# One PSUM pool of wide buffers for scores and maxima, and one reduce for the maxima of two heads

## The chip, the cores and the metric

The kernel runs on the 8 cores of one Trainium2 chip. Each core computes one element of the batch by itself, and nothing passes between cores. The metric is the device time of one execution in microseconds, that of the slowest core. In this text PE is TensorE, DVE is VectorE, ACT is ScalarE, POOL is GpSimd and SP is the engine that issues the DMAs.

## What is computed

For each of 8 elements a state x of 256 x 128 passes through four blocks. The first mixes experts by a router and reads the context by a softmax; the second and third are transformer blocks with attention of 16 heads of 8 columns, over x itself (256 keys) and over the context (1601 keys, masked once); the last is attention over the context again. In short:

```python
def mha(x, ctx, wq, bq, wk, bk, wv, bv, wo, bo, mask=None):
    q = (x @ wq + bq).reshape(Bq, Nq, H, HD)
    k = (ctx @ wk + bk).reshape(Bq, Nk, H, HD)
    v = (ctx @ wv + bv).reshape(Bq, Nk, H, HD)
    scores = jnp.einsum('bqhd,bkhd->bhqk', q, k) / np.sqrt(HD)
    if mask is not None:
        scores = jnp.where(mask[:, None, None, :].astype(bool), scores, -jnp.inf)
    attn = jax.nn.softmax(scores.astype(jnp.float32), axis=-1).astype(scores.dtype)
    out = jnp.einsum('bhqk,bkhd->bqhd', attn, v).reshape(Bq, Nq, D)
    return out @ wo + bo

x = _L0_xcond_ref(x, cond_1024, ctx_1024, ...)
x = _L1_xcond_ref(x, cond_1024, ctx_1024, ...)
x = _L2_xcond_ref(x, cond_1024, ctx_1024, mask_BxS2_ik0, ...)
x = _L3_xcond_ref(x, ctx_1024, cond_1024, ...)
return x
```

## The kernel before

*Stages.* A first block (`proto_...` steps) projects the context, mixes the experts and stores the keys of unit 1 to HBM, from where they come back as stacks of rows. Then come five units of attention: 0 and 2 over x itself, 1, 3 and 4 over the context, with an MLP behind units 1 and 3. A unit has four jobs, written (unit, s, g): a half s of the 256 queries, and a group g of eight heads, held as four pairs of heads.

*One job over the context.* Softmax takes the true maximum of each query and head out of the exponent, so the maxima come first. A `max` step is one matmul of one head of a pair (`par`) against 401 keys into a ring bank (L1034), and one DVE reduce of it into `chunk_max` (L1492); a job has 4 x 4 x 2 = 32 of these. `neg` makes the negated maxima on DVE (L1394 to L1396), transposes them on PE (L1049), and ACT copies them twice into `q_stack` (L1281), where they are a further row of the queries. Then follow 13 tiles of 128 keys. `scores` is four matmuls of 256 columns into a two-bank buffer (L1056), keys in rows, four pairs in columns; ACT takes the exp of all 1024 columns into `probs` (L1288), and `values` is sixteen matmuls into `ob` (L1077). `take` has ACT copy `ob` (L1293). Behind a half, a chain of small steps follows: `spread` (L1089; DVE L1524, L1525), `o_turn` (L1096), `project` (L1103), the norm, `turn` (L824), `query` (L997), and the stack of the next queries (L782; ACT L1264).

*Self units.* A job has two tiles of keys and four `self_max` steps, each of two matmuls of 256 columns (L1043) and one reduce of 512 (L1498).

*PSUM.* It has eight banks of 512 floats a partition. `st` is two buffers of two banks, taken in turn by the steps in TURN_STEPS, all of them read by ACT: scores, stacks, hidden and the context's projections. `ring` is three banks, taken in turn by all other steps, maxima among them, some read by DVE and some by ACT (RING_READER). `ob` is one bank. A step waits for the reading of the step that had its buffer before it:

```python
def turn(step):
    return st[:, TURN_AT[step] % 2, :]

def bank(step):
    return ring[:, RING_AT[step] % RING_BANKS, :]
```

*Order.* `plan()` writes one list of steps, and each engine goes through its own parts of it in that order; PE never passes a step that waits. The maxima of the next job are dealt out between the tiles of the running job: each tile has two slots with half of SHARE (three maxima a tile), and a chain step counts as so many maxima (AS_MAXIMA). Where the next job can't be prepared in time, at the start of units 1 and 3, the kernel waits with maxima and nothing to score (WAITED_MAXIMA a slot, besides what the slot gives).

## Time and profile before

| | us |
|---|---|
| three runs | 558.99, 569.81, 574.34 |
| median of them | 569.81 |
| span of the profiled execution (core 4, the slowest) | 557.7 |
| the eight cores' spans in it | 546.7 to 557.7 |
| PE, DVE, ACT, POOL busy in it | 444.0, 321.8, 306.7, 87.4 |

The profiled execution is one more execution, so its time is not one of the three; its span goes from the first to the last instruction of a core, and what lies around a span in a timed run is not in it. Busy time of PE and its weight loads (PEld) overlap. A row such as "L1056 PE MATMUL st<-q_stack,k_stack" names the line of the kernel, the engine, the operation and the tiles that it writes and reads, without the number of the buffer.

### The profile page before, as it was taken

The numbers are of one execution on the slowest core, as the hardware profiler recorded it, in microseconds if no ns is written. First come the engines' busy times: TensorE is split into PE (matmuls) and PEld (weight loads), VectorE is DVE, ScalarE is ACT, GpSimd is POOL, SyncE is SP. The second block draws the span as 40 slices with busy tenths as digits, with TensorE's granted clock in tenths as the row PEclk, the third lists the DMA queues.
The fourth block names the chain that finished last, engine by engine and source line by source line (L and its number), as shares of the span: only waits on it lengthen the run. The fifth ranks groups of instructions, "written<-read, shape, count | busy, mean of one in ns | idle before, by whom it ended". The sixth has DMA issues, their size and how long they took to land.

```text
span 557.7 us, 12291 instructions; the slowest of 8 cores (546.7 to 557.7 us)
## 1 busy us (share of the span) xinstructions
PE 444.0 (80%) x4866; PEld 288.5 (52%) x4866; DVE 321.8 (58%) x825; ACT 306.7 (55%) x428; POOL 87.4 (16%) x143
## 2 busy tenths in 40 slices
PE   0899796677678888788747768798897889888986
PEld 0557675545434545555435446455564556555554
DVE  4273356653486868631135438678885587668810
ACT  0331335555225666668525554566568766866585
POOL 5634006630000042220000000600002002200000
PEclk9999877968678999979856689899999999999999
DMA  7950000455100004450000000055500000000000
GB/s 196 321 173 0 1 0 1 122 61 71 17 0 2 2 1 121 74 109 26 1 2 0 2 1 1 10 128 68 65 2 3 1 1 2 1 2 2 7 2 6
DMA packets 7783, 22.41 MB, mean 40 GB/s; under 512 B 926, under 2 KB 3551, under 8 KB 7154
## 3 DMA queue, kind: packets, MB, share of 16 engines
q1 hardware_dynamic: 7728, 21.62, 17.8%
q8 instruction: 41, 0.67, 0.5%
q14 instruction: 14, 0.11, 0.1%
HBM read 17.79 MB, written 3.82 MB: 39 GB/s over the span
## 4 chain that ended last, share of the span: by engine, by line
PE 57%; DVE 12%; ACT 10%; DMA 10%; issue 6%; POOL 4%; SPq 1%; ACTq 0%
PE ob L1077 14%; PE ring L1034 12%; PE st L1056 11%; DMA k_stack<-k_scratch 6%; DVE chunk_max L1492 5%; PE st L782 5%; ACT probs L1288 3%; DMA ctx_rows<-in_ctx 2%; PE st L808 2%; PE ring L782 2%; PE st L816 1%; ACT q_stack L1281 1%; PE ob L921 1%; PE st L799 1%; PE ring L844 1%
## 5 line engine op out<-in xcount | busy, mean ns | idle before, releaser
L1492 DVE TENSOR_REDUCE chunk_max<-ring 128x1 f32<-128x401 f32 (+1 forms) x384 | 197.5, 567 | 60.9 <-PE ring L1034 55.3
L1288 ACT ACTIVATE probs<-st 128x1024 f32<-128x1024 f32 (+1 forms) x172 | 174.3, 1023 | 69.1 <-PE st L1056 67.8
L1034 PE MATMUL ring<-k_stack,q_stack 128*128 128x401 bf16 (+1 forms) x384 | 111.8, 345 | 14.3 <-DMA k_stack<-k_scratch 5.4
L1077 PE MATMUL ob<-probs,v_ones 128*16 128x128 f32 (+1 forms) x2752 | 112.9, 284 | 9.3 <-ACT probs L1288 4.4
L1056 PE MATMUL st<-q_stack,k_stack 128*128 128x256 bf16 (+1 forms) x624 | 94.9, 276 | 3.0 <-ACT q_stack L1281 1.1
L1077 PEld LDWEIGHTS ob<-probs,v_ones 128*16 128x16 f32 (+1 forms) x2752 | 62.6, 98 | 51.9 <-issue 32.3
L1056 PEld LDWEIGHTS st<-q_stack,k_stack 128*128 128x128 bf16 (+1 forms) x624 | 58.4, 99 | 29.4 <-issue 9.8
L1034 PEld LDWEIGHTS ring<-k_stack,q_stack 128*128 128x128 bf16 x384 | 29.7, 98 | 51.3 <-issue 39.4
L746 POOL TENSOR_TENSOR kf<-kf,k_parts 128x401 f32<-128x401 f32 (+1 forms) x12 | 11.4, 951 | 228.5 <-ACT k_parts L1146 228.5
L1281 ACT ACTIVATE q_stack<-ring 8x512 bf16<-8x512 bf16 x40 | 23.5, 588 | 25.1 <-PE ring L1049 24.7
L782 PE MATMUL st<-parts,const_bits 128*128 128x128 bf16 x336 | 29.6, 259 | 5.6 <-DVE parts L1519 3.4
L1498 DVE TENSOR_REDUCE chunk_max<-ring 128x2 f32<-128x512 f32 x32 | 20.4, 686 | 20.9 <-PE ring L1043 20.8
L1524 DVE RECIPROCAL den_inv<-ring 128x16 f32<-128x16 f32 x10 | 2.6, 256 | 50.1 <-PE ring L1089 50.0
L782 PEld LDWEIGHTS st<-parts,const_bits 128*128 128x128 bf16 x336 | 26.5, 119 | 9.3 <-issue 4.5
L1264 ACT ACTIVATE q_stack<-st 64x512 bf16<-64x512 f32 x32 | 18.9, 590 | 18.6 <-PE st L782 18.4
L760 POOL TENSOR_SCALAR root<-rstd,root 128x1 f32<-128x1 f32 x18 | 6.1, 340 | 137.7 <-DVE rstd L1341 136.5
L1049 PE MATMUL ring<-const_bits,neg_cols 128*128 128x128 bf16 x20 | 4.8, 242 | 24.0 <-DVE neg_cols L1396 24.0
L1043 PE MATMUL ring<-self_stack,q_stack 128*128 128x256 bf16 x64 | 13.0, 339 | 8.7 <-ACT q_stack L1281 7.9
L799 PE MATMUL st<-const,ctx_rows 128*128 128x128 f32 (+1 forms) x39 | 7.5, 367 | 14.4 <-DMA ctx_rows<-in_ctx 14.4
L1517 DVE TENSOR_TENSOR whole<-whole,parts 128x128 f32<-128x128 f32 x14 | 4.3, 304 | 24.2 <-ACT parts L1244 24.2
L1049 PEld LDWEIGHTS ring<-const_bits,neg_cols 128*128 128x128 bf16 x20 | 2.0, 98 | 29.8 <-DVE neg_cols L1396 29.8
L1293 ACT ACTIVATE o_sums<-ob 128x256 f32<-128x256 f32 x20 | 7.6, 381 | 16.5 <-PE ob L1077 16.4
(189 smaller groups left out, 518.8 us busy)
## 6 DMA issues: line engine op xcount, KB each, us to landing
k_stack<-k_scratch SPq DMA_DIRECT2D x36, 200.1 KB
k_scratch<-k_parts SPq DMA_DIRECT2D x3, 1200.8 KB, 5.3
main_weights<-in_weights_main SPq DMA_DIRECT2D x1, 2304.0 KB, 22.0
const_bits<-in_const_bits SPq DMA_DIRECT2D x1, 1536.0 KB, 26.5
k_stack<-in_weights_proto SPq DMA_DIRECT2D x1, 1408.0 KB, 17.5
k_stack<-in_weights_sequence SPq DMA_DIRECT2D x1, 1284.5 KB, 13.4
k_stack<-in_fixed_rows SPq DMA_DIRECT2D x6, 200.2 KB
ctx_rows<-in_ctx SPq DMA_DIRECT2D x1, 768.0 KB
```

Of the source, the lines that this page charges most:

```text
L746: link(pool.tensor_tensor(kf[:, at], kf[:, at], k_parts[:, 0, at], ALU.subtract))
L782: ins = pe.matmul(dst, lhs, rhs, start=(n == 0), stop=(n == len(pairs) - 1), skip_group_check=True)
L799: ins = pe.transpose(buf[:, at:at + r], ctx_rows[0:r, t, :], ident[0:r, 0:r])
L1034: pe.matmul(free_bank(step)[:, 0:n], q_stack[:, pair, par, half(s)], stack(u)[:, pair, c * MXW:c * MXW + n], start=True, stop=True).then_i ...
L1043: ins = pe.matmul(buf[:, par * T:(par + 1) * T], q_stack[:, pair, par, half(s)], stack(u)[:, pair, 0:T], start=True, stop=True, skip_group ...
L1056: ins = pe.matmul(buf[0:r, j * 2 * QH:(j + 1) * 2 * QH], stack(u)[:, GP * g + j, t * 128:t * 128 + r], q_stack[:, GP * g + j, :, half(s)], ...
L1077: ins = pe.matmul(ob[32 * j:32 * j + VW, half(par)], vx[VALUES_OF[u]][0:r, t, 2 * (GP * g + j) + par, :], probs[0:r, PROBS_AT[made] % 2, a ...
L1264: ins = act.activation(q_stack[at, pairs, par, half(s)], buf[at], ACT.Copy)
L1281: ins = act.activation(q_stack[at, GP * g:GP * (g + 1), par, half(s)], buf[at, 0:QH].unsqueeze(1).to_broadcast([MAXROWS, GP, QH]), ACT.Copy)
L1288: act.activation(p[0:r, :], buf[0:r, :], ACT.Exp, scale=SCALE8).then_inc(st_read, 1)
L1492: dve.tensor_reduce(chunk_max[:, j, par, c:c + 1], buf[:, 0:min(MXW, NC - c * MXW)], AX.X, ALU.max).then_inc(ring_read["dve"], 1)
L1498: dve.tensor_reduce(chunk_max[:, j, :, 0], buf.rearrange("p (s n) -> p s n", s=2), AX.X, ALU.max).then_inc(ring_read["dve"], 1)
```

## The change

The eight banks are divided anew: `st` is three buffers of two banks, `ring` is one bank, `ob` one bank. The maxima move from `ring` to `st`: one `max` step is now the two matmuls of both heads of a pair, each into a bank of one buffer, and one reduce of 128 x 2 x 401; a `self_max` step holds two pairs, four matmuls and a reduce of 1024 elements; `proto_max` holds both halves. The buffers of `st` are taken in turn in the order of the program by all of TURN_STEPS, and as they are read by two engines now, the semaphore of their reading becomes two. The planner's numbers are halved, as a maximum stands for two, but WAITED_MAXIMA goes from 3 to 2, which is 4 of the old ones a slot.

```diff
-AS_MAXIMA = {"spread": 1, "project": 3, "mlp_out": 3, "query": 2.5, "self_keys": 2.5}
-SHARE = 3.0
+AS_MAXIMA = {"spread": 0.5, "project": 1.5, "mlp_out": 1.5, "query": 1.25, "self_keys": 1.25}
+SHARE = 1.5
...
-WAITED_MAXIMA = 3
+WAITED_MAXIMA = 2
...
-            at = [("self_max", u, s, g, j) for j in range(GP)]
+            at = [("self_max", u, s, g, jj) for jj in range(GP // 2)]
         else:
-            at = [("max", u, s, g, j, par, c) for j in range(GP) for c in range(CHUNKS) for par in range(2)]
+            at = [("max", u, s, g, j, c) for j in range(GP) for c in range(CHUNKS)]
...
-TURN_STEPS = ("ctx_turn", "proto_keys", "proto_values", "proto_scores", "proto_logits", "proto_experts",
+MAX_STEPS = ("proto_max", "max", "self_max")
+TURN_STEPS = (*MAX_STEPS, "ctx_turn", "proto_keys", "proto_values", "proto_scores", "proto_logits", "proto_experts",
...
-RING_BANKS = 3
+RING_BANKS = 1
+TURN_BUFFERS = 3
+TURN_READER = {name: "dve" if name in MAX_STEPS else "act" for name in TURN_STEPS}
...
-        st = ctx.enter_context(nc.psum_tensor("st", [128, 2, TURN], F32))
+        st = ctx.enter_context(nc.psum_tensor("st", [128, TURN_BUFFERS, TURN], F32))
...
-            return st[:, TURN_AT[step] % 2, :]
+            return st[:, TURN_AT[step] % TURN_BUFFERS, :]
...
             def turn_is_read(engine, step):
-            engine.wait_ge(st_read, TURN_AT[step] + 1)
+            engine.wait_ge(st_read[TURN_READER[step[0]]], TURN_RANK[step] + 1)
...
                 n = TURN_AT[step]
-                if n >= 2:
-                    pe.wait_ge(st_read, n - 1)
+                if n >= TURN_BUFFERS:
+                    turn_is_read(pe, TURN_USES[n - TURN_BUFFERS])
...
             def maximum(step):
-                _, u, s, g, j, par, c = step
+                _, u, s, g, j, c = step
                 keys_there(u)
                 turn_is_read(pe, ("stack", u, s, g))
-                pair, n = GP * g + j, min(MXW, NC - c * MXW)
-                pe.matmul(free_bank(step)[:, 0:n], q_stack[:, pair, par, half(s)],
-                          stack(u)[:, pair, c * MXW:c * MXW + n], start=True, stop=True).then_inc(ring_full, 1)
+                pair, n, buf = GP * g + j, min(MXW, NC - c * MXW), free_turn(step)
+                for par in range(2):
+                    ins = pe.matmul(buf[:, par * 512:par * 512 + n], q_stack[:, pair, par, half(s)],
+                                    stack(u)[:, pair, c * MXW:c * MXW + n], start=True, stop=True)
+                ins.then_inc(st_full, 1)
...
-                _, u, s, g, j, par, c = step
-                buf = ring_is_full(dve, step)
-                dve.tensor_reduce(chunk_max[:, j, par, c:c + 1], buf[:, 0:min(MXW, NC - c * MXW)], AX.X,
-                                  ALU.max).then_inc(ring_read["dve"], 1)
+                _, u, s, g, j, c = step
+                buf = turn_is_full(dve, step).rearrange("p (s n) -> p s n", s=2)
+                dve.tensor_reduce(chunk_max[:, j, :, c], buf[:, :, 0:min(MXW, NC - c * MXW)], AX.X,
+                                  ALU.max).then_inc(st_read["dve"], 1)
```

How the order changes is seen at two places on PE. The first is a stretch of steady scoring in job (3,1,1), with the maxima of job (4,0,0) between its tiles. In these rows L1034 is a maximum, L1056 a score matmul, L1077 a value matmul. Before:

```order
L1034 MATMUL ring<-k_stack,q_stack 128x401 [waits ring_read_dve,st_read,k_loaded] x2
L1056 MATMUL st<-q_stack,k_stack 128x256 [waits st_read,ring_read_act]
L1056 MATMUL st<-q_stack,k_stack 128x256 x3
L1034 MATMUL ring<-k_stack,q_stack 128x401 [waits ring_read_dve,st_read,k_loaded]
L1077 MATMUL ob<-probs,v_ones 16x128 [waits st_read]
L1077 MATMUL ob<-probs,v_ones 16x128 x7
L1034 MATMUL ring<-k_stack,q_stack 128x401 [waits ring_read_dve,st_read,k_loaded]
L1034 MATMUL ring<-k_stack,q_stack 128x398 [waits ring_read_dve,st_read,k_loaded]
L1056 MATMUL st<-q_stack,k_stack 128x256 [waits st_read,ring_read_act]
L1056 MATMUL st<-q_stack,k_stack 128x256 x3
L1034 MATMUL ring<-k_stack,q_stack 128x398 [waits ring_read_dve,st_read,k_loaded]
L1077 MATMUL ob<-probs,v_ones 16x128 [waits st_read]
```

After, where L1043 is a maximum, L1068 a score matmul, L1089 a value matmul:

```order
L1043 MATMUL st<-k_stack,q_stack 128x401 [waits st_read_dve,st_read_act,k_loaded]
L1043 MATMUL st<-k_stack,q_stack 128x401
L1068 MATMUL st<-q_stack,k_stack 128x256 [waits st_read_dve,ring_read_act]
L1068 MATMUL st<-q_stack,k_stack 128x256 x3
L1043 MATMUL st<-k_stack,q_stack 128x401 [waits st_read_act,k_loaded]
L1043 MATMUL st<-k_stack,q_stack 128x401
L1089 MATMUL ob<-probs,v_ones 16x128 [waits st_read_act]
L1089 MATMUL ob<-probs,v_ones 16x128 x7
L1043 MATMUL st<-k_stack,q_stack 128x401 [waits st_read_dve,st_read_act,k_loaded]
L1043 MATMUL st<-k_stack,q_stack 128x401
L1068 MATMUL st<-q_stack,k_stack 128x256 [waits st_read_act,ring_read_act]
L1068 MATMUL st<-q_stack,k_stack 128x256 x3
```

Maxima stand in pairs on one wait, a tile has one or two pairs in place of three single ones, and a score turn waits for `st_read_act` or `st_read_dve`, by who read the buffer last, where it waited for ACT in its own pool.

The second is the end of unit 2's first half. L1049 is the transpose of neg, L1089 is spread, L1056 scores and L1077 values. Before:

```order
L1056 MATMUL st<-q_stack,self_stack 128x256 [waits st_read,ring_read_act]
L1056 MATMUL st<-q_stack,self_stack 128x256 x3
L1056 MATMUL st<-q_stack,self_stack 128x256 [waits st_read,ring_read_act]
L1056 MATMUL st<-q_stack,self_stack 128x256 x3
L1049 MATMUL ring<-const_bits,neg_cols 128x128 [waits ring_read_dve,neg_ready]
L1089 MATMUL ring<-const,o_sums 128x4x9 [waits ring_read_dve,sums_taken]
L1089 MATMUL ring<-const,o_sums 128x4x9 x3
L1077 MATMUL ob<-probs,v_ones 16x128 [waits ring_read_act,sums_taken,st_read]
```

After, where these are L1061, L1101, L1068 and L1089:

```order
L1068 MATMUL st<-q_stack,self_stack 128x256 [waits st_read_act,ring_read_act]
L1068 MATMUL st<-q_stack,self_stack 128x256 x3
L1068 MATMUL st<-q_stack,self_stack 128x256 [waits st_read_dve,ring_read_act]
L1068 MATMUL st<-q_stack,self_stack 128x256 x3
L1061 MATMUL ring<-const_bits,neg_cols 128x128 [waits ring_read_act,neg_ready]
L1101 MATMUL ring<-const,o_sums 128x4x9 [waits ring_read_act,sums_taken]
L1101 MATMUL ring<-const,o_sums 128x4x9 x3
L1089 MATMUL ob<-probs,v_ones 16x128 [waits ring_read_act,sums_taken,st_read_act]
```

Neg and spread keep their places, and spread now waits for ACT's reading of the ring (the neg columns) where it waited for a DVE reading.

## Rows read from the trace of the kernel before

**Rows 1.** The page: busy time of each engine, and the chain that ended last, by engine.
```profile
PE 444.0 (80%) x4866; PEld 288.5 (52%) x4866; DVE 321.8 (58%) x825; ACT 306.7 (55%) x428; POOL 87.4 (16%) x143
...
PE 57%; DVE 12%; ACT 10%; DMA 10%; issue 6%; POOL 4%; SPq 1%; ACTq 0%
```

**Rows 2.** Windows of core 4: length, busy us (count) of PE, PEld, DVE, ACT, POOL; clock, DMA.
```profile
440.90:457.00 16.10, 15.26 (x213) 8.91 (x211) 15.38 (x31) 10.60 (x11) 0.00 (x0) 1.00 0.00 1
539.80:551.30 11.50, 10.90 (x199) 6.33 (x199) 0.00 (x0) 10.23 (x10) 0.00 (x0) 1.00 0.01 3
144.40:168.50 24.10, 19.14 (x100) 11.84 (x101) 20.21 (x53) 6.23 (x12) 0.00 (x0) 0.76 0.00 1
333.50:358.20 24.70, 19.78 (x122) 12.78 (x123) 21.01 (x53) 12.52 (x20) 6.46 (x9) 0.91 0.00 1
```

**Rows 3.** Timeline of a steady tile: start us, us, engine, line, operation [idle before <-releaser].
```profile
444.72 1.02 ACT L1288 ACTIVATE probs<-st 128x1024 f32<-128x1024 f32 x1 [0.59 <-PE st L1056]
...
444.79 0.63 PE L1077 MATMUL ob<-probs,v_ones 128*16 128x128 f32 x16
...
445.35 0.52 PE L1034 MATMUL ring<-k_stack,q_stack 128*128 128x401 bf16 x2
...
445.70 0.60 PE L1056 MATMUL st<-q_stack,k_stack 128*128 128x256 bf16 x4
...
446.14 0.33 PE L1034 MATMUL ring<-k_stack,q_stack 128*128 128x401 bf16 x1
446.34 1.02 ACT L1288 ACTIVATE probs<-st 128x1024 f32<-128x1024 f32 x1 [0.59 <-PE st L1056]
...
446.40 0.63 PE L1077 MATMUL ob<-probs,v_ones 128*16 128x128 f32 x16
```

**Rows 4.** Groups by line and shape: the two reduces, busy us, mean ns | idle before.
```profile
L1492 DVE TENSOR_REDUCE chunk_max<-ring 128x1 f32<-128x401 f32 x288 | 151.0, 568 | 57.7 <-PE ring L1034 53.7
...
L1498 DVE TENSOR_REDUCE chunk_max<-ring 128x2 f32<-128x512 f32 x32 | 20.4, 686 | 20.9 <-PE ring L1043 20.8
```

**Rows 5.** Timeline of DVE in the wait of unit 1, its four runs of reduces.
```profile
145.02 1.54 DVE L1492 TENSOR_REDUCE chunk_max<-ring 128x1 f32<-128x401 f32 x3 [6.96 <-PE ring L1034]
...
150.93 5.98 DVE L1492 TENSOR_REDUCE chunk_max<-ring 128x1 f32<-128x401 f32 x12
...
158.35 2.97 DVE L1492 TENSOR_REDUCE chunk_max<-ring 128x1 f32<-128x398 f32 x6
...
162.18 5.52 DVE L1492 TENSOR_REDUCE chunk_max<-ring 128x1 f32<-128x401 f32 x11 [0.85 <-PE ring L1034]
```

**Rows 6.** Waits by engine: us in total, times, longest us.
```profile
PE ring L1049 <- DVE neg_cols L1396: 24.0, 15, 2.3
...
PE ring L1043 <- ACT q_stack L1281: 7.9, 6, 2.4
```

**Rows 7.** Timeline around the neg step of a job of unit 1.
```profile
188.39 0.33 PE L1034 MATMUL ring<-k_stack,q_stack 128*128 128x398 bf16 x1
...
190.24 0.23 PE L1049 MATMUL ring<-const_bits,neg_cols 128*128 128x128 bf16 x1 [1.52 <-DVE neg_cols L1396]
...
190.51 1.19 ACT L1281 ACTIVATE q_stack<-ring 8x512 bf16<-8x512 bf16 x2 [0.90 <-PE ring L1049]
```

**Rows 8.** Timeline of the first block: two reads of the ring; the chain's key load.
```profile
17.93 0.80 ACT L1174 ACTIVATE xT<-ring,columns 128x128 f32<-128x128 f32 x2
...
71.58 0.28 ACT L1221 ACTIVATE gate_rows<-ring 128x128 f32<-128x128 f32 x1
...
108.23 36.19 DMA k_stack<-k_scratch
```

**Rows 9.** Timeline of the self unit 2: self maxima, spread, neg copies.
```profile
316.77 1.01 PE L1043 MATMUL ring<-self_stack,q_stack 128*128 128x256 bf16 x4 [2.40 <-ACT q_stack L1281]
...
320.62 1.03 PE L1089 MATMUL ring<-const,o_sums 128*128 128x36 f32 x8
...
322.29 1.19 ACT L1281 ACTIVATE q_stack<-ring 8x512 bf16<-8x512 bf16 x2
```

More of the change, by code:

```diff
@@ L101, in plan @@
     add(("proto_query",))
-    for s in range(HALVES):
-        for c in range(CHUNKS):
-            add(("proto_max", s, c))
+    for c in range(CHUNKS):
+        add(("proto_max", c))
     for c in range(TURNS_OF_CTX):
@@ L839, in proto_max @@
             def proto_max(step):
-                _, s, c = step
+                c = step[1]
                 ring_is_read(pe, ("proto_query",))
                 turn_is_read(pe, last_of("proto_keys"))
-                n = min(MXW, NC - c * MXW)
-                pe.matmul(free_bank(step)[:, 0:n], qf0[:, half(s)], kf[:, c * MXW:c * MXW + n], start=True,
-                          stop=True).then_inc(ring_full, 1)
+                n, buf = min(MXW, NC - c * MXW), free_turn(step)
+                for s in range(HALVES):
+                    ins = pe.matmul(buf[:, s * 512:s * 512 + n], qf0[:, half(s)], kf[:, c * MXW:c * MXW + n], start=True,
+                                    stop=True)
+                ins.then_inc(st_full, 1)
             def proto_neg(step):
```

63 lines of the change are left out of this document (35 added, 28 removed).

## The prediction

> **What bounds the kernel now.** I read the page first. TensorE (PE) is busy for 80% of the span, VectorE (DVE) for 58%, ScalarE (ACT) for 55%, and the chain that ended last lies on PE for 57%, on DVE for 12% and on ACT for 10% [rows 1]. These are means over stages, so I went on to busy time by stretch, in four places [rows 2]. In a steady stretch of scoring with maxima (440.90 to 457.00) PE is busy for 15.26 of 16.10 us and DVE for 15.38: both are nearly full, and the question of this case is which of them sets the pace. In a stretch of scoring without maxima (539.80 to 551.30) DVE does nothing and PE is busy for 10.90 of 11.50 us. In the two stretches in which a unit waits for its own first maxima, DVE has 20.21 of 24.10 us and 21.01 of 24.70, and there PE waits.
>
> The timeline of a steady tile settles the pace [rows 3]. Values start at 444.79 and again at 446.40, a period of 1.61 us. PE's pieces in it add up to that without a wait: values 444.79 to 445.35 (0.56), two maxima to 445.70 (0.35), four score matmuls to 446.14 (0.44), one maximum and the turn to the next values to 446.40 (0.26). No row of PE there shows an idle time before it. ACT's exp takes 1.02 us and idles for 0.59 in each tile, waiting for PE. DVE's 31 reduces of the stretch [rows 2] leave it 0.72 us idle in 16.10. So PE sets the period, DVE is only just behind it.
>
> **The change, part by part.** The matmuls stay the same 4866. What changes is the number of reduces, and which buffer each matmul waits for.
>
> *Reduces.* A reduce of 401 columns takes 568 ns and one of 512 takes 686 [rows 4], so 1.06 ns a column and 142 ns that do not depend on columns. A reduce of 802 should take 142 + 802 x 1.063 = 0.995 us, against 2 x 0.568 = 1.136. For 192 pairs that is 27 us of DVE time. In rows where DVE is never idle the reduces follow each other faster than their own duration, 12 in 5.98 us, or 0.498 [rows 5]; by that pace a pair takes 0.996, and a double one 0.995 less the same 0.07 of overlap, 0.925, a gain of 0.07 a pair or 13 us in all. Of this almost all lies in scoring tiles, beside PE's full period, and is worth nothing there as long as PE sets the pace.
>
> *Where DVE does set the pace.* Unit 1 waits for 32 maxima, and its reduces are the four runs of [rows 5]: 3 + 12 + 6 + 11 = 32 in 16.01 us. Sixteen double ones save 16 x 0.07 = 1.1 us. The 0.85 us that DVE idles before 162.18, because three maxima stand behind twelve stack matmuls on PE, goes too: two double reduces, 1.9 us of work, are then queued ahead of the stack. Against this the second stack of the half now comes behind the neg step, so that its copies (1.19 us, as those of neg) are between the neg copies and the first exp on ACT; I take 0.5 for it. Together -1.5, with bounds -3.5 (all idle time of DVE in the stretch but 0.4) and 0. In unit 3 four ctx steps in a row fall on the same buffer in rotation and have to pass ACT one after the other: the gain is eaten, and I take +0.5 (-1.5 to +1.5).
>
> *The new waits of scores.* Before, scores have two buffers of their own. Now they draw on three with the maxima, in order of the program. In the steady order every second score turn follows two double maxima [the order of (3,1,1) shown with the change], so it gets the buffer of the score turn just before it, and waits for that turn's exp. From the last matmul of the one turn to the first of the next PE has 0.11 + double maximum 0.43 + values 0.57 + double maximum 0.35 = 1.46 us; the exp needs 0.31 to start (the last score matmul starts three steps of 0.11 after 445.70, at 446.03; the exp at 446.34), 1.02 to run and about 0.1 to release, 1.43 [rows 3]. The spare is 0.03 us, where before values were the first to wait for an exp, with 0.6 to spare (exp ends at 445.74, values at 446.40). So in a steady tile I expect no stall, or one of hundredths. Some 110 tiles carry maxima, half of them with such a turn: 55 x 0.05 is about 3, of which I take 2; the bounds are 0 and 55 x 0.2 = 11.
>
> *Neg.* After the last maximum of a job PE waits for DVE: 24.0 us in 15 waits before [rows 6]. In one of them the last maximum starts at 188.39 and neg at 190.24 [rows 7]. DVE then still has reduces to end. The double one ends later by what its second half takes, less what DVE was behind: 0.1 to 0.25 for each of 10 such jobs, +1.5 (0 to 2.5). Behind neg ACT copies twice (1.19 us together [rows 7]) before the next exp. Such a late exp cost PE time beyond 0.6 us before; now, where the next score turn waits for it, beyond 0.03. The difference is at most 0.57 a job, or 6 us in 10; I take 0.4, +4 (0 to 6), since not every neg is followed by such a turn.
>
> *The single small bank.* Three steps of the first block are pairs in series on it: the second of two turns, of two gate products and of two output products waits until the first is read, 0.28 to 0.40 us each (0.80 are two reads) and the way there and back [rows 8]. All three lie before the keys are stored, and the first maxima of unit 1 wait for the load that follows (36.19 us): +1.4 (1 to 2). In the self unit 2 the wait of 2.40 us of a self maximum for the neg copies in a ring bank goes away [rows 9]. But right behind the last neg stands spread, at 320.62 now, and on one bank it has to wait until ACT has read the neg columns, at 322.29 + 1.19 = 323.48 [rows 9]: +2.9. The other waits of that kind (7.9 us in 6 [rows 6], most of the rest in unit 0, hidden behind the load of the keys) give 0.7 more: 2.9 - 2.4 - 0.7 = -0.2 (-3 to +2). The three projections of the next self unit pass one bank in series, three reads of 0.4, +1.2; the third wide buffer lets its scores start about 1 earlier; and one more spread waits for the read of a query, 0.2: +0.4 (0 to 1.4).
>
> *Stacks of unit 4.* Before, a maximum stands right behind a stack and waits for ACT's two copies of it, about 1.19 us as those of neg; now a score turn (0.44) and more lie between, twice: I take -0.5 each, -1 (0 to -1.5).
>
> *Sum.* -1.5 + 0.5 + 2 + 1.5 + 4 + 1.4 - 0.2 + 0.4 - 1 = 7.1, about +7 us, made against the profiled execution. Its span is 557.7 us; the fastest of the three runs, 558.99, is 1.3 above it, and the median, 569.81, is 12.1 above. With the first offset the forecast is 557.7 + 7 + 1.3 = 566.0, with the median's 576.8. I take the middle, 571. With all bounds on one side it would be -8 or +26 us; they are not likely to fall together.
>
> **The rivals.**
>
> *DVE is the pacer, and the change relieves it (faster).* For: DVE is busy for 15.38 of 16.10 us, more than PE [rows 2]; then all of the 27 us count, less the 7 of new waits. This gives 20 us under the time before: 539 by the span, 550 by the median, 544 in the middle. Against: PE's pieces add up to the whole period, DVE's reduces run at 0.498 when they can, and ACT waits for PE, not PE for DVE. The Trainium skill speaks for this side: by "VectorE: DVE Perf Modes", section "The TRN2 errata", an instruction has a fixed cost beside that of its elements, "a single large tile pays it once; many small tiles pay it per-tile", so the change would pay all through. The 142 ns of [rows 4] agree with a fixed cost, and the timeline denies that it is on the path. Chance 0.12.
>
> *Scores wait for the exp of the turn before (slower).* One mechanism: score turn, double maximum, values, double maximum, score turn in the same buffer, with 0.03 us to spare. If the way from PE to ACT and back is longer by 0.1 or 0.2 than I read, or DVE has not read the maximum in time, each tile of some 110 gets 0.1 to 0.2: 11 to 22 us in place of my 2, or 580 to 591. It decides from about 0.1 a tile on. For: the spare is as small as the error of the reading. Against: half of the turns wait for a maximum that DVE has read long ago. Chance 0.27.
>
> *The small bank costs more than its rows say.* Each of the 20 negs holds it for 1.2 to 3 us, and a spread, turn or query near it waits. If four more meet, +8: it would be 578 to 580, at the edge. Its chance is within the 0.27.
>
> *The change does what it says and little of it shows (the forecast).* The reduces fall by half and the time stays within 2%, on the upper side. Chance 0.61.
>
> **How the numbers follow.** A measurement of this kernel can tell about 2% from no change, 11 us. The forecast of 571 and its own range of 562 to 580 lie within it: 0.61. Slower by more than that holds 0.27, faster 0.12. The range of 8 in 10 reaches to 556 at the low end, which leaves out most of the first rival, and to 586 at the high end, which takes in half of the second: 556 to 586.
>
> **What would show it.** In the profile of the changed kernel: 192 reduces of 802 columns at about 1.0 us, and DVE's busy time lower by 25 to 30 us; a steady period of 1.60 to 1.66 us; score matmuls that wait for probs at a few hundredths, more after a neg; spread of unit 2 waiting for the neg copies for about 3 us; the wait of PE for the neg columns near 25 us; the first maxima of unit 1 to its neg 22 us in place of 24. I am wrong if the steady period falls below 1.55 (then DVE paced it), or if it rises above 1.72 with scores waiting for ACT or DVE.

## The result and the profile after

The changed kernel takes 587.4 us (583.97 to 590.86, 4 runs) against 569.15 before (558.99 to 574.34, 4 runs): a ratio of 1.048, 95% interval 1.036 to 1.060. Timed again on another chip it is 587.06 against 565.92, 1.040 (1.035 to 1.045). So it is slower by 4 to 5%, and the forecast of 571 and its range to 586 were too low. Some executions of a kernel, whichever it is, run a per cent or more longer than its others: ratios and their intervals are made without them, medians and ranges with them, and the profiled executions of b, f, g, h, j, k, n, o, u and both r below were among them.

The page after, of its slowest core (core 1):

```profile
PE 470.5 (80%) x4866; PEld 299.8 (51%) x4866; DVE 305.4 (52%) x613; ACT 307.5 (52%) x428; POOL 87.8 (15%) x143
...
PE 62%; ACT 15%; DVE 12%; issue 7%; POOL 2%; DMA 1%; SPq 0%; ACTq 0%; DVEq 0%
...
L1504 DVE TENSOR_REDUCE chunk_max<-st 128x2 f32<-128x802 f32 x192 | 183.5, 990 | 93.3 <-PE st L1043 93.1
```

Against [rows 1, 4]: 192 reduces of 990 ns in place of 384 of 568, and DVE's busy time falls by 16 us (the prediction had 25 to 30). The matmuls are still 4866, but PE is busy for longer with them. The page before was of core 4, so core 4 stands here too: span and mean granted clock of cores after.

```profile
core 4: 577.3 us, clock 0.888
```

Core 4 had 557.7 us and 0.900 before; over the eight cores the median span goes from 553.7 to 576.7. I split each core's span into PE busy (the union of its matmuls) and PE idle. Medians of the cores: busy 442.2 to 455.5, idle 112.0 to 121.1. Of the 23 us, 13 are the same matmuls taking longer, and 9 are more waiting. The prediction had +7 for the waiting, and nothing for the matmuls. The loss grows along the whole program: by the medians of the cores the first neg of unit 1 comes 3.8 us later than before, that of unit 2 9.3, of unit 3 10.4, of unit 4 17.3.

Where a lower clock comes from shows in the timeline of PE on core 4, in job (3,1,0):

```profile
440.06 0.23 PE L1061 MATMUL ring<-const_bits,neg_cols 128*128 128x128 bf16 x1 [1.75 <-DVE neg_cols L1408]
440.16 0.60 PE L1068 MATMUL st<-q_stack,k_stack 128*128 128x256 bf16 x4
440.69 0.63 PE L1089 MATMUL ob<-probs,v_ones 128*16 128x128 f32 x16
441.25 1.03 PE L1068 MATMUL st<-q_stack,k_stack 128*128 128x256 bf16 x4
...
445.52 1.06 PE L1089 MATMUL ob<-probs,v_ones 128*16 128x128 f32 x16
446.50 1.03 PE L1068 MATMUL st<-q_stack,k_stack 128*128 128x256 bf16 x4
...
448.98 0.60 PE L1068 MATMUL st<-q_stack,k_stack 128*128 128x256 bf16 x4
```

Four score matmuls take 0.60 us, then 1.03, then 0.60 again, and sixteen value matmuls 0.63 and then 1.06, with no wait inside them. Busy time and clock of the stretch say why (columns: stretch, length, PE, PEld, DVE, ACT and POOL busy, granted clock, DMA share, GB/s):

```profile
440.00:441.00 1.00, 0.94 (x17) 0.71 (x21) 0.00 (x1) 0.66 (x2) 0.92 (x2) 1.00 0.00 0
441.00:448.90 7.90, 7.48 (x86) 4.28 (x79) 0.81 (x3) 5.47 (x8) 0.24 (x1) 0.57 0.00 0
448.90:452.00 3.10, 2.47 (x41) 1.80 (x39) 0.00 (x1) 2.78 (x5) 0.00 (x0) 1.00 0.02 5
```

PE waited 1.75 us for the neg columns, and shortly behind it the granted clock is 0.57: most of the 7.9 us at 1.2 GHz, the lower of its two levels, until it is 2.4 GHz again. Two more such stretches stand on this core (390 to 393 and 503 to 510), each behind a wait for neg. Before, the matmuls behind the same neg kept their duration:

```profile
426.23 0.23 PE L1049 MATMUL ring<-const_bits,neg_cols 128*128 128x128 bf16 x1 [1.64 <-DVE neg_cols L1396]
426.33 0.60 PE L1056 MATMUL st<-q_stack,k_stack 128*128 128x256 bf16 x4
...
428.31 0.61 PE L1056 MATMUL st<-q_stack,k_stack 128*128 128x256 bf16 x4
```

Not every wait is followed by the lower clock. The last seven negs, on eight cores, make 56 waits. Before, they took 1.33 to 1.65 us, and the clock fell within 4 us behind none of them; after, they took 1.75 to 1.80, and it fell behind 19 (behind 27 in p, the changed kernel once more).

On core 4 the five jobs from (3,1,0) to (4,1,0) had a clock of 1.00 throughout before the change. Their windows, first before and then after; in each the first row is (3,1,0), the second (4,0,0):

```profile
410.16:438.34 28.18, 22.78 (x323) 14.80 (x320) 14.38 (x42) 21.32 (x31) 6.13 (x16) 1.00 0.01 2
...
461.42:490.73 29.31, 24.64 (x334) 16.07 (x333) 18.61 (x50) 21.92 (x30) 6.12 (x16) 1.00 0.01 2
...
sum 126.92, PE 111.76 PEld 69.88 DVE 87.55 ACT 88.86 POOL 12.25; mean PE 22.35 PEld 13.98 DVE 17.51 ACT 17.77 POOL 2.45
```

```profile
418.50:450.40 31.90, 26.86 (x341) 17.10 (x338) 15.20 (x33) 21.12 (x30) 6.16 (x16) 0.89 0.01 2
...
473.85:507.65 33.80, 27.55 (x346) 17.95 (x345) 18.08 (x36) 22.04 (x31) 6.12 (x16) 0.93 0.01 1
...
sum 137.86, PE 117.78 PEld 71.15 DVE 82.99 ACT 88.47 POOL 12.28; mean PE 23.55 PEld 14.23 DVE 16.60 ACT 17.69 POOL 2.46
```

The Trainium skill, "TensorE: Matmul & The Clock Gate", section "A second HAM failure mode: psum-queue depth-cycling", tells of a kernel that went through its PSUM banks in turn, in which short idle times between groups of matmuls sent the clock back and forth between its two levels; a matmul at the full clock took as long as in another kernel, and the throughput suffered. The rows agree on the two levels (0.60 us a score turn at 1.00, and 0.89 and 0.93 as the clock of whole jobs); the idle times here are single waits of 1.75 us.

Over the eight cores these five jobs take 126.9 us before and 137.9 after (medians); of the 11 us, 6 are longer busy time and 5 waiting.

PE's waits that changed, on core 4 after (us in total, times, longest):

```profile
PE ring L1061 <- DVE neg_cols L1408: 29.2, 18, 2.5
...
PE ring L1101 <- ACT q_stack L1293: 4.8, 2, 2.8
...
PE st L1068 <- ACT hT L1314: 4.1, 3, 1.4
```

Neg waits go from 24.0 [rows 6] to 29.2. The wait of spread for the neg copies, 2.84 us in unit 2, is the one forecast. That of scores for `hT`, the reading of hidden out of a shared buffer, I had not seen.

The steady tile after (values, the reduces, values two tiles on):

```profile
454.79 0.63 PE L1089 MATMUL ob<-probs,v_ones 128*16 128x128 f32 x16
...
455.91 2.79 DVE L1504 TENSOR_REDUCE chunk_max<-st 128x2 f32<-128x796 f32 x3 [0.45 <-PE st L1043]
...
458.04 0.63 PE L1089 MATMUL ob<-probs,v_ones 128*16 128x128 f32 x16
```

Two tiles take 3.25 us, a period of 1.625 against 1.61 [rows 3], and no row of PE in it shows a wait for DVE or ACT. Three reduces that follow each other take 2.79, 0.93 each, as worked out from [rows 5].

### The profile page after: what moved, and what is told of

The parts are those of the page before. It is cut to its first block, busy times and chain, and to the rows that moved or that the text cites. A ratio compares the mean times of both kernels' runs of the same rounds, so it can differ in the third digit from the quotient of the medians.

```text
span 586.9 us, 11853 instructions; the slowest of 8 cores (571.1 to 586.9 us)
## 1 busy us (share of the span) xinstructions
PE 470.5 (80%) x4866; PEld 299.8 (51%) x4866; DVE 305.4 (52%) x613; ACT 307.5 (52%) x428; POOL 87.8 (15%) x143
## 4 chain that ended last, share of the span: by engine, by line
PE 62%; ACT 15%; DVE 12%; issue 7%; POOL 2%; DMA 1%; SPq 0%; ACTq 0%; DVEq 0%
PE ob L1089 14%; PE st L1068 11%; PE st L1043 10%; PE st L788 6%; ACT probs L1300 5%; DVE chunk_max L1504 4%; PE ring L788 3%; PE ring L1101 3%; PE st L814 2%; PE st L822 2%; PE ring L1005 2%; ACT q_stack L1293 2%; DVE chunk_max L1511 1%; DMA ctx_rows<-in_ctx 1%; PE st L1055 1%
## 5 line engine op out<-in xcount | busy, mean ns | idle before, releaser
L1504 DVE TENSOR_REDUCE chunk_max<-st 128x2 f32<-128x802 f32 x192 | 183.5, 990 | 93.3 <-PE st L1043 93.1
L1089 PE MATMUL ob<-probs,v_ones 128*16 128x128 f32 (+1 forms) x2752 | 116.7, 293 | 8.1 <-ACT probs L1300 5.7
L1043 PE MATMUL st<-k_stack,q_stack 128*128 128x401 bf16 (+1 forms) x384 | 102.9, 356 | 5.9 <-DVE chunk_max L1504 2.6
L1068 PE MATMUL st<-q_stack,k_stack 128*128 128x256 bf16 (+1 forms) x624 | 100.3, 287 | 7.8 <-ACT hT L1314 4.1
L1089 PEld LDWEIGHTS ob<-probs,v_ones 128*16 128x16 f32 (+1 forms) x2752 | 63.9, 100 | 54.7 <-issue 32.2
L1068 PEld LDWEIGHTS st<-q_stack,k_stack 128*128 128x128 bf16 (+1 forms) x624 | 58.2, 103 | 41.2 <-issue 23.9
L1043 PEld LDWEIGHTS st<-k_stack,q_stack 128*128 128x128 bf16 x384 | 28.3, 99 | 39.9 <-issue 34.3
L788 PE MATMUL st<-parts,const_bits 128*128 128x128 bf16 x336 | 32.6, 277 | 1.7 <-ACT k_parts L1158 0.9
L788 PEld LDWEIGHTS st<-parts,const_bits 128*128 128x128 bf16 x336 | 30.2, 131 | 4.9 <-issue 4.5
L1511 DVE TENSOR_REDUCE chunk_max<-st 128x4 f32<-128x1024 f32 x16 | 18.9, 1221 | 17.7 <-PE st L1055 17.7
L1061 PE MATMUL ring<-const_bits,neg_cols 128*128 128x128 bf16 x20 | 4.8, 242 | 27.4 <-DVE neg_cols L1408 27.4
L1101 PE MATMUL ring<-const,o_sums 128*128 128x36 f32 x80 | 15.1, 348 | 8.2 <-ACT q_stack L1293 5.5
L1061 PEld LDWEIGHTS ring<-const_bits,neg_cols 128*128 128x128 bf16 x20 | 2.0, 98 | 34.4 <-DVE neg_cols L1408 34.3
L1101 PEld LDWEIGHTS ring<-const,o_sums 128*128 128x128 f32 x80 | 14.1, 266 | 10.2 <-issue 7.9
```

Of the source, the lines that this page charges most:

```text
L788: ins = pe.matmul(dst, lhs, rhs, start=(n == 0), stop=(n == len(pairs) - 1), skip_group_check=True)
L1043: ins = pe.matmul(buf[:, par * 512:par * 512 + n], q_stack[:, pair, par, half(s)], stack(u)[:, pair, c * MXW:c * MXW + n], start=True, sto ...
L1068: ins = pe.matmul(buf[0:r, j * 2 * QH:(j + 1) * 2 * QH], stack(u)[:, GP * g + j, t * 128:t * 128 + r], q_stack[:, GP * g + j, :, half(s)], ...
L1089: ins = pe.matmul(ob[32 * j:32 * j + VW, half(par)], vx[VALUES_OF[u]][0:r, t, 2 * (GP * g + j) + par, :], probs[0:r, PROBS_AT[made] % 2, a ...
L1101: ins = pe.matmul(heads[:, g, par], o_sums[:, g, half(par)], pick, start=True, stop=True, skip_group_check=True)
L1504: dve.tensor_reduce(chunk_max[:, j, :, c], buf[:, :, 0:min(MXW, NC - c * MXW)], AX.X, ALU.max).then_inc(st_read["dve"], 1)
```

## The experiments

Ratios are to the kernel before on the same chip. "Job" times are medians of the eight cores in one profiled execution.

| run | what | median us | ratio, 95% |
|---|---|---|---|
| a_two_reduces | after, two reduces again | 591.4 | 1.038, 1.024 to 1.053 |
| b_split_ring | before, ring split 2 + 1 | 615.81 | (before: 565.59) |
| c_hidden_small | after, hidden in the small bank | 587.94 | 1.043, 1.033 to 1.054 |
| d_share | after, maxima dealt out faster | 588.61 | 1.041, 1.030 to 1.051 |
| e_prep_wide | after, projections in wide buffers | 582.39 | 1.032, 1.024 to 1.040 |
| f_free_choice | after, buffers not in rotation | 588.22 | 1.034, 1.024 to 1.045 |
| g_neg_delay | before, neg 0.7 us later | 578.63 | 1.018, 1.008 to 1.029 |
| n_delay_filler | g, with filler in the waits | 580.64 | 1.020, 1.016 to 1.025 |
| j_filler | after, with filler in the waits | 587.2 | 1.028, 1.019 to 1.038 |
| k_before_filler | before, with filler | 572.77 | 0.994, 0.985 to 1.003 |
| u_warm | before, more filler | 568.89 | 1.001, 0.997 to 1.006 |
| h_late_neg | after, neg three slots later | 580.65 | 1.022, 1.010 to 1.034 |
| i_before_late | before, neg later | 573.2 | 1.004, 0.997 to 1.011 |
| q_spread_first | after, spread ahead of the last neg | 583.28 | 1.030, 1.023 to 1.037 |
| p_change_again | after, unchanged | 587.06 | 1.040, 1.035 to 1.045 |
| o_all_undone | after with h, c, e and q | 568.74 | 1.009, 1.005 to 1.013 |
| r_shift48 | o, PE's stream moved by 48 matmuls | 568.91 | 1.001, 0.995 to 1.008 |
| r_shift80 | o, moved by 80 | 568.56 | 1.005, 1.000 to 1.010 |

**The reduce by itself.**

```diff
-                dve.tensor_reduce(chunk_max[:, j, :, c], buf[:, :, 0:min(MXW, NC - c * MXW)], AX.X,
+                for par in range(2):
+                    ins = dve.tensor_reduce(chunk_max[:, j, par, c:c + 1], buf[:, par, ...], AX.X, ALU.max)
```

> The changed kernel, but each double maximum is reduced by two DVE instructions of 401 columns in place of one of 802; buffers, order and waits stay. Theory (DVE is off the path in scoring, the loss is in waits for buffers): 0 to +4 us against the changed kernel at the same clock, from neg (0.07 to 0.15 in each of 10 jobs) and from the two starts of units 1 and 3 (1 us each); DVE busy +25 us. Rival (the one instruction is worth its 27 us of DVE time, and something else costs 46): +15 us or more. Second rival (one long reduce is what makes neg late): faster by 2 us or more.

DVE is busy for 316 us again (11 more, not the 25 expected), and the ratio is 1.038, within the spread of after. So the merged instruction is worth nothing that an interval of 8 us to either side shows, and the loss does not come from it.

**The small bank, and the two banks of maxima.**

```diff
+MAX_BANKS = 2
...
-            return ring[:, RING_AT[step] % RING_BANKS, :]
+            return ring[:, RING_BANK[step], :]
```

> The kernel before, but its three ring banks are divided: two for the maxima, one for all other steps; single reduces, two wide buffers and the order stay. Theory (the single small bank is a third to a half of the loss): +5 to +9 us against the kernel before; the first self maxima of unit 0 start some 10 us later, of which 4 to 6 us show at the first maximum of unit 1, behind the load of the keys; spread of unit 2 waits about 3 us for the neg copies. Rival (all of the loss is in the shared wide buffers): within 2 us of the kernel before.

Its fastest run, 606.31, is 41 us above the median before, several times what I expected: two banks of maxima don't keep DVE ahead. PE waits for reduces, most scoring jobs take 1 to 4 us more, and so the run doesn't price the small bank as a whole.

```profile
PE ring L1042 <- DVE chunk_max L1500: 12.3, 31, 1.4
```

What it does show is the start: with one bank for the small steps the first neg of unit 0 comes at 119.0 us, as after (118.8; before 106.3), and the first maximum of unit 1 at 147.6, as after (148.2; before 141.7). Of these 6 us, 2.8 are there when the issue of unit 1's key loads ends.

```diff
+WIDE = {"gates": "dve", "biases": "dve", "self_keys": "act", "self_values": "act"}
+TURN_STEPS = (*MAX_STEPS, *WIDE, "ctx_turn", ...
```

> The changed kernel, but four kinds of small steps (gates, biases, the projections of self keys and self values) leave the single small bank for the wide buffers. Theory (on one small bank these steps pass ACT and DVE one after the other): the first neg of unit 0, at 118.8 us in the changed kernel and 106.3 before (medians of the cores), comes 6 to 10 us earlier, and the neg of (1,0,0) 3 to 5 us earlier, which is the gain of the whole. Rival (the keys' load hides all of it): first neg earlier, neg of (1,0,0) within 1 us.

The first neg comes 9 us earlier, at 109.8, but then the first maximum of unit 1 waits for its keys, and the neg of job (1,0,0) comes 0.9 us earlier than after (169.2 to 170.1):

```profile
PE st L1053 <- DMA k_stack<-k_scratch: 8.6, 1, 8.6
```

So by this run the load of the keys hides all of unit 0 but 0.9 us. But the load itself differs between executions (from the end of its issue to the first maximum 37.0 us here, 34.6 before), and in o below, which has this edit too, the neg of (1,0,0) comes at 166.4, against 169.7 in h without it: there unit 0 cost 3 us. The whole is about 1% better than after, at the edge of the two intervals.

**Sharing of the wide buffers.**

```diff
-               "proto_mix": "act"}
+               "proto_mix": "act", "hidden": "act"}
```

> The changed kernel, but the hidden steps of the MLPs (one bank wide) go to the small bank and leave the three wide buffers to scores, maxima, stacks and context. Theory: the three waits of a score turn for the hidden step's reads (1.4 us each over the normal distance, 4.2 us in the waits) go, -3 to -5 us against the changed kernel. Rival (those score turns would wait for the exp behind the table loads anyway): -1 to +1.

The waits for `hT` go from scores, and jobs (1,1,0), (3,1,0) and (4,0,0) are shorter by 0.4 to 1.9 us; in the time of the whole the 3 to 5 us don't show.

```diff
+            if name.startswith("proto") or name == "ctx_turn" and step[1] != "L3":
+                b = TURN_AT[step] % TURN_BUFFERS
+            else:
+                b = min(range(TURN_BUFFERS), key=lambda k: (max(free[k][0] + 0.05, pe), free[k][0]))
```

> The changed kernel, but behind the first block each step takes that one of the three wide buffers which by a simple estimate is read first, in place of strict rotation; order of the steps, the small bank and the double reduces stay. Theory (score turns wait for an exp behind the neg copies, and for the hidden step's reads, only because rotation gives them that buffer): the waits of score turns for ACT (7.7 us in 9 gaps between a maximum and a score turn) fall under 3 us, and the jobs of units 1, 3 and 4 shorten by 6 to 12 us in all. Rival (the three buffers are simply too few for scores and maxima): same within 3 us.

No gain that can be told from after: 1.034, with an interval of 1% to either side, and in the profile seven cores stand 1.8 to 3.5 us in (3,0,1) for another reason (the pauses below). Taking the buffers in turn is not the main cause; a few us are not excluded.

```diff
-SHARE = 1.5
+SHARE = 1.53
```

> The changed kernel with SHARE 1.53 in place of 1.5, so that neg stands 3, 5, 4, 3, 5, 4, 3, 3, 3, 4 tiles before the end of the jobs ahead, where the changed kernel has 2, 4, 4, 2, 4, 4, 2, 1, 2, 3 and the kernel before 3, 5, 6, 3, 5, 6, 3, 3, 3, 4. Theory of waits for buffers: only job (4,0,0), where neg stands one tile from the end, gains, 1.5 to 2.5 us. Rival (halving the planner's numbers moved the maxima too late and that is the loss): -6 us or more.

Nothing: that the planner deals the maxima out too late is not the main cause. In the profile all eight cores stand 3.2 to 4.6 us in (1,1,0) (the pauses below), so a gain of some us may be hidden.

**The clock.** Here nothing of PSUM is touched; DVE only runs two instructions of no use, 0.7 us together, ahead of neg in 12 jobs of the kernel before.

```diff
+                if u not in SELF_UNITS:
+                    link(dve.memset(idle_tile[:], 0.0))
+                    link(dve.tensor_tensor(idle_tile[:], idle_tile[:], idle_tile[:], ALU.add))
```

> The kernel before with two DVE instructions that do nothing useful ahead of the neg arithmetic of each job over the context (a fill and an addition of 256 columns of a tile of their own, about 0.8 us together), so that PE waits longer in twelve places. If a wait costs its own length: +8 to +11 us and the same granted clock, 0.900 to 0.905. If a longer wait also makes TensorE's granted clock fall in the stretch behind it: +13 us or more, and a mean clock under 0.895.

Waits alone bring both signs of the changed kernel: PE idle 121.4 us and PE busy 453.3 (before 112.0 and 442.2), and 1.018. Over the runs that make the ratio the mean clock is 0.892, against 0.903 before. The last seven negs wait 2.2 to 2.5 us, and the clock falls behind 34 of the 56. The same picture stands behind its neg as after:

```profile
436.61 0.23 PE L1050 MATMUL ring<-const_bits,neg_cols 128*128 128x128 bf16 x1 [2.50 <-DVE neg_cols L1397]
436.71 0.60 PE L1057 MATMUL st<-q_stack,k_stack 128*128 128x256 bf16 x4
...
439.76 1.03 PE L1057 MATMUL st<-q_stack,k_stack 128*128 128x256 bf16 x4
```

The counter-test gives PE matmuls that nobody reads (`k` on the kernel before, `n` on g) while it waits:

```diff
+                    for _ in range(18):
+                        pe.matmul(ob[:, T:2 * T], identb, stack(u)[:, 0, 0:T], start=False, stop=False, ...)
```

> The kernel before with the two idle DVE instructions ahead of neg (run g_neg_delay: waits of PE longer by 0.7 us in twelve places, PE busy 453 in place of 442 us) and 18 filler matmuls ahead of the ten waits in scoring. Theory: the wait keeps its length but the clock does not fall behind it: the time lies 6 to 10 us over the kernel before, where g_neg_delay was 14 over it, and the mean clock is 0.90. If the filler does nothing: as g_neg_delay, 578 us.

> The kernel before with 12 such matmuls ahead of each of the ten waits for neg. Theory: its clock falls little behind these waits (1.87 us each), so at most 0 to -3 us; if the clock depends on all of PE's idle time and not on these waits, no change or slower by 1 to 3.

The five jobs of core 4, first g and then n:

```profile
419.69:449.35 29.66, 24.27 (x323) 15.63 (x321) 15.07 (x44) 21.26 (x30) 6.13 (x16) 0.94 0.01 2
...
sum 135.69, PE 117.53 PEld 72.25 DVE 91.25 ACT 89.06 POOL 12.26; mean PE 23.51 PEld 14.45 DVE 18.25 ACT 17.81 POOL 2.45
```

```profile
425.49:454.55 29.06, 24.74 (x341) 16.56 (x338) 15.08 (x44) 21.35 (x30) 6.17 (x16) 1.00 0.01 2
...
sum 131.25, PE 121.58 PEld 78.60 DVE 91.08 ACT 88.96 POOL 12.33; mean PE 24.32 PEld 15.72 DVE 18.22 ACT 17.79 POOL 2.47
```

With filler each of the five costs what was added, 0.85 to 0.88 us: 131.25 - 126.92 = 4.33. Without it they cost 8.77, with clocks of 0.93 to 1.00. Core 4 is one of the dearer cores: by the medians of the eight the five jobs take 126.9 us before, 131.2 in n and 133.4 in g, so the same added wait costs 4.3 with filler and 6.4 without. With filler the clock falls behind none of the 56 negs. In these jobs a third (medians) to a half (core 4) of the price of a wait is the clock behind it.

In the whole, n is not faster than g (1.020 and 1.018): a gain of 2 to 4 us is within these intervals, and in the profile of n five cores stand 4.4 to 5.5 us in (1,0,1) by the pauses below, in that of g all eight 1.5 to 5.1 in (1,1,0). So the gain is shown for these jobs and not for the whole, and filler is no repair. On the kernel before it changes nothing (0.994, not clear of noise), and more of it in the chain between units neither, although the mean clock of the runs of the ratio rises from 0.902 to 0.911:

> The kernel before with filler matmuls whose result nobody reads: 12 ahead of each of the ten waits for neg in scoring, and 20 ahead of two turns that wait 3.7 us for the norm in the chain from unit 1 to unit 2. Theory (matmuls behind a wait run at half the clock): -3 to -8 us against the kernel before. If the clock falls there for another reason than idle time: within 2 us.

On the changed kernel:

> The changed kernel, but PE, ahead of each of the ten waits for neg that lie in scoring, issues 14 matmuls of 256 columns whose result nobody reads (into the unused half of the bank of the sums), some 1.5 us at full clock in a wait of 2.09. They add work and shorten nothing. Theory (idle time of PE lowers its granted clock, and the slower matmuls are 13 of the 23 us): time falls by 5 to 10 us against the changed kernel, mean clock up from 0.88 to 0.89 or more. If the waits cost only themselves: the same, or some us slower where the filler outlasts the wait.

It brings 1.028 in place of 1.040, with intervals that meet, although job (3,0,1) is 12 us longer than before in its profile, by pauses that are told of below. The five jobs take 134.7 us in place of 137.9, with filler that costs PE time of its own.

The other way is to take the waits away: neg three half-tiles later, when DVE is done.

```diff
+HOLD = 3
...
+        if not now and maxima and len(maxima[0][1]) == 1 and held[0] > 0:
+            held[0] -= 1
...
-        some_maxima(n)
+        some_maxima(n, now=share == 0)
```

> The changed kernel, but the neg step of the next job over the context stands three half-tiles later in the order than the last maximum, behind a score turn and two value steps, and SHARE is 1.7 so that the maxima end earlier; the two waits at the start of units 1 and 3 stay. Theory (PE's waits for neg, 2.09 us each in 10 jobs, are paid in full and lower the clock behind them): -10 us or more against the changed kernel, mean clock up from 0.88 to 0.89 or more. If the wait is only moved to the exp behind the neg copies: -3 to -8.

> The kernel before with the neg step three half-tiles later in the order than the last maximum, and SHARE 3.4 in place of 3.0, the same rule as in h_late_neg. Theory: ten waits of 1.87 us shrink to a few tenths, part of it comes back as waits for the exp behind the neg copies: -6 to -14 us against the kernel before, mean clock 0.905 to 0.92. If these waits only move: within 3 us.

Neg waits fall from 29.2 to 15.3 us, and the ratio to 1.022, although (3,0,0) and (3,0,1) are 9 and 5 us longer than before, by the same pauses. The five jobs take 130.0 us in place of 137.9, with the clock up from 0.950 to 0.974. The mean clock of the whole does not reach the expected 0.89 (0.884 over the runs of the ratio), and PE's busy time in the profile, 455.8 us, is that of after: the clock is low around the pauses. On the kernel before the same edit gains nothing (1.004), though I expected 6 to 14 us: its waits were not followed by the lower clock in these jobs, and their own length did not come back as time.

```diff
+            first = pending and any(at and at[0][1][0] == "spread" for at in pending)
+            if first:
+                slot(0, SELF_PACE, extra=False)
```

> The changed kernel, but in the self units spread stands ahead of the last neg, not behind it, so that it does not wait for ACT's copies of the neg columns. Theory (job (2,1,0) is 4.45 us longer than before because of this wait): -3 to -4.5 us in that job, -2 to -4 in the whole. Rival (the wait moves to neg, and to the exps behind it): within 1.5 us.

Job (2,1,0) is 1.6 us longer than before in place of 3.0 to 4.5, and neg then waits 1.2 us for DVE. The ratio is 1.030, although all eight cores stand 3.7 to 6.7 us in (1,1,0) in its profile. Beside it ran the changed kernel once more:

> The changed kernel itself, once more, beside the kernel before and the next two on one chip. Both theories: 1.03 to 1.05 times the kernel before, mean granted clock 0.875 to 0.885 against 0.90; PE busy 13 us longer than before with the same matmuls and idle 9 us longer.

The ratio is 1.040, and the split repeats: PE busy 456.4 us and idle 123.2.

**All together.** The edits of h, c, e and q on the changed kernel.

> The changed kernel with four costs taken out that the runs point to, its three shared buffers, single small bank and double reduces kept: neg three half-tiles later (SHARE 1.7), hidden on the small bank, gates, biases and the self projections on the wide buffers, and in the self units spread ahead of the last neg. If these waits, with the clock that falls behind them, are the whole loss: within 1% of the kernel before. If sharing itself costs more: still over 2% slower, as h_late_neg with its neg alone was (1.02).

The ratio is 1.009, PE busy 447.4, and the five jobs take 127.8 us (126.9 before). So the listed waits, with the clock behind them, are nearly the whole loss. What is left in the profile stands mostly in two jobs: (3,0,0) takes 38.1 us (29.3 before) and (3,0,1) 29.0 (23.0). There PE stands in the middle of sixteen value matmuls for nothing that the profile shows, here on core 4:

```profile
376.43 0.62 PE L1116 MATMUL ob<-probs,v_ones 128*16 128x128 f32 x15
...
384.31 0.40 PE L1116 MATMUL ob<-probs,v_ones 128*16 128x128 f32 x1 [7.26 <-issue]
```

Counted along PE's records (matmuls and weight loads with its waits) the pauses of all cores lie at two places, 5563 and 5819, 256 apart; h pauses at the same two, j at 6075 and 6331, again multiples of 256 on. The key loads of the last unit are issued at 367.8 to 371.9 us. The instruction queue's next packet of 16 KB moves at 380.7, and PE goes on behind it. To see whether the place in the stream decides, I moved the stream:

```diff
+                if (u, s, g, j, c) == (1, 0, 0, 0, 0):
+                    for _ in range(48):
+                        pe.matmul(ob[:, T:T + D], identb, identb, start=False, stop=False, skip_group_check=True)
```

> The version with all undone, and 48 matmuls that nobody reads ahead of the first maximum of unit 1, where PE waits 9.5 us for the keys. In the version without them PE stood for 3 to 7 us in (3,0,0) or (3,0,1) for nothing that the profile shows, at two places of its instruction stream that are 256 apart, and the packets of the instruction queue came some 12 us behind the passing of the place before, when that fell into the first 2 us of the issue of unit 4's key loads. Theory (the loads delay the refill of PE's instructions): the places move about 3 us towards the start, ahead of the loads; (3,0,0) is about 29.3 and (3,0,1) about 23.3 us instead of 38.1 and 29.0, and the ratio falls from 1.009 to 0.985 to 1.00. Rival (a step of the program waits, whatever its place in the stream): both jobs stay, ratio 1.009. Second rival: the pause only moves to a later place, 256 or 512 on; then the jobs change and the ratio hardly does.

> The same with 80 such matmuls: the places move about 5 us towards the start. Theory: no pause in (3,0,0), ratio 0.985 to 1.00 unless the next place now falls into the issue of the loads. Rival: jobs and ratio stay at 38.1 and 29.0 us and 1.009. Second rival: a pause at a later place.

With 48, all eight cores still pause, 5.0 to 6.8 us, at place 5819 as it now stands, in another line of the program (a score matmul of (3,0,0)); (3,0,1) has none and takes 22.5 us:

```profile
PE st L1098 <- issue: 6.2, 1, 6.2
```

With 80, no core pauses, the packets come within 3 us of the places, and the jobs take 30.6 and 22.5 us. So a pause goes with a place in the stream, not with a step of the program; whether it comes also differs between executions of one program (below). That the loads beside it hold up the packet is argued from the times alone, as no run moved the loads.

The same pauses stand in other runs, the kernel before among them, here on core 5 in (1,1,0):

```profile
223.80 0.41 PE L1077 MATMUL ob<-probs,v_ones 128*16 128x128 f32 x6
228.19 1.04 PE L1077 MATMUL ob<-probs,v_ones 128*16 128x128 f32 x10 [3.99 <-issue]
```

Before has one on every core (1.6 to 4.0 us), after none, and p, the same program as after, one on five cores (2.0 to 3.1 us). Of those over 1.5 us behind unit 0, in all runs, the places lie whole multiples of 256 records apart, to one record. So a difference of some 5 us between two of these kernels can be theirs.

The median span falls from 565.0 to 561.4 and 559.0 us. The timed ratios of 1.001 and 1.005 lie below 1.009 within their intervals, but not below 1.00, as I had expected. No version here beats the kernel before by more than the noise.

## Why the prediction was wrong

*The step that failed* is the sum. The working began with "The matmuls stay the same 4866", and the sum took every matmul at the duration that it had before. It was right on the count and wrong on the price: +13 us of the +23 are the same matmuls at the lower clock. The 7 us of new waits were seen as a cost of their own length, not as something that slows what follows. That waits do so is shown by g, and by n in five jobs; for the changed kernel itself o shows that PE's busy time goes back (455.5 to 447.4) when they go. Of the 13 us, 6 lie in those five jobs.

*The terms of the waiting*, by what they measured. The measured rows overlap (a job holds its neg, its exp and its clock too) and are not to be added up:

| term | forecast | measured |
|---|---|---|
| unit 1, first maximum to neg | -1.5 | -2.2 |
| ... and the stack now behind neg | 0.5, in the -1.5 | job (1,0,0) +2.9 |
| first block, to the end of the issue of the keys | +1.4 | +2.9 (p 2.3, b 2.8) |
| unit 0 behind the load of the keys | hidden | 1 (e) to 3 (o against h) |
| unit 3, first maximum to neg | +0.5 | +0.2 (p 0.7) |
| scores behind the exp, steady | +2 | 0.015 a tile, about +1.6 |
| neg | +1.5 | 0.2 in each of 10 jobs, +2 |
| exp behind the neg copies | +4 | about 0.6 in 7 jobs, +4 |
| stacks of unit 4 | -1 | -1.6 (two waits of 1.33 before; 0.63 and 0.48 after) |
| unit 2, its four jobs | -0.2 | +2 (spread waits 2.84, forecast 2.9) |
| scores behind hidden | not seen | 4.1 in 3 waits |

PE's idle time grew by 9 us against 7, so the waits were nearly right in sum, and partly by luck, as errors of both signs met. Three terms were mis-sized: the first block, the stack behind neg, and unit 2, where the price of spread was right but the gain of the others was not. One wait was missed. Unit 0 is 12.5 us later; the prediction called this hidden, and 1 to 3 us of it were not. With it the neg of (1,0,0) comes 3.8 us later than before, where the terms for the first block and unit 1 add up to nothing.

*The rivals.* DVE as the pacer falls: the period is 1.625, and two reduces for one change nothing that shows (a). The sentence quoted for it from the Trainium skill ("VectorE: DVE Perf Modes", section "The TRN2 errata") is about operands in SBUF, while these reduces read PSUM, for which the section's table has a fixed term too; back to back little of it is left here, with 0.93 us for one reduce against twice 0.498 for two. Scores that wait for the exp in every tile fall too: the sign was theirs, the mechanism was not, as the steady tile has no wait. The point that would have proven me wrong by the prediction's own list, a period above 1.72, did not occur; the list had no entry for the clock. That the small bank costs more than its rows say was nearest, at 578 to 580, and by the start of unit 1 it did; the clock was not in it either.

*Open* stays how much of the clock's 13 us comes from each single wait: the stretches at 1.2 GHz lie behind different negs in different runs and on different cores, and 7 of the 13 us lie outside the five jobs, where no run took waits and clock apart. It also stays open why the next packet comes late at some places beside the loads and in time at others: after has its places 1.2 us ahead of and 7 us behind the start of the issue, and no pause.

## What to carry to other kernels

Where TensorE is nearly full at its upper clock, price a new wait by its length and by what it may do to the clock behind it (here 4.3 us of added waiting cost 6.4 over five jobs by the median of the cores, 8.8 on core 4), and look in the trace for matmuls whose duration doubles with no wait inside them. Split the change of the span into busy and idle of the bounding engine before looking for a cause. The merged instruction on an engine beside the bound gained nothing here, and the buffers that it needs were taken from others: count for each step that shares them who reads them next.

## What the runs showed of the hardware

- Some waits of 1.75 to 2.5 us in a nearly full stream were followed by several us at 1.2 GHz (0.57 granted in 441.0 to 448.9, 1.00 before and behind): 19 of 56 after, 34 of 56 in g, none of 56 before, where they took 1.33 to 1.65 us, and none of 56 in n, where matmuls that nobody reads filled most of the wait.
- Without pauses and at clock 1.00 a job takes the same on all eight cores: (3,0,1) took 23.03 us on each before, 23.88 or 23.89 on each in n.
- PE stood 3 to 8 us at places of its own instruction stream 256 records apart, while key loads held the DMA engines at a share of about 0.53; with 80 more matmuls far ahead of them no core did. The same program had none in one profiled execution (after), and one on five of eight cores in another (p).
